# Context turned ahead of time and loaded twice; filter blocks later in ScalarE's order

### What is the reference?

```python
def _L0_xattn_ref(v, k, bias, x1, x2, num_heads):     # v = layernorm(x), x1 = x2 = ctx
    B, D, L = v.shape                                 # 16, 256, 512
    H = D // num_heads                                # 32 groups of 8 rows
    vr, x1r, x2r = (a.reshape(B, H, num_heads, L) for a in (v, x1, x2))
    kv = vr[:, :, :, None, :] * x2r[:, :, None, :, :]
    k_f = jnp.fft.rfft(k, n=2 * L)
    y = jnp.fft.irfft(jnp.fft.rfft(kv, n=2 * L) * k_f[None, :, None, None, :], n=2 * L)[..., :L]
    y = y + kv * bias.reshape(H, num_heads)[None, :, :, None, None]
    return jnp.einsum('bhijl,bhil->bhjl', y, x1r).reshape(B, D, L)

x = x + _L0_xattn_ref(_layernorm(x), k, fside, ctx, ctx, 8)
x = x + _L0_ffn_ref(_layernorm(x), ...)   # shared expert and 64 routed experts, top 6
```

### Which lines change?

The host hands over ctx a second time, in turned order, as `ctx_turned` with one 128 x 512 block per tile. SyncE loads it twice per tile: into `pT`, which GpSimd's products read, and into `cT`, which VectorE's multiplication reads. The transposes of ctx on TensorE and the copy of cT on ScalarE are gone with their semaphores. The plain rows `ct` are still loaded for the skip term. ScalarE makes the filter blocks of the next tile behind the squares of the layer norm, ahead of the second high part, and no longer at the head of its iteration.

```diff
         vT = sb("vT", [P, 2, NC, P])
         cT = sb("cT", [P, 2, NC, P])
+        pT = sb("pT", [P, 2, NC, P])
...
+            def load_turned(h, s):
+                if not among(h, 0, 1):
+                    sp.wait_ge(z_done, (h - 1) * NC)
+                sp.dma_start(cT[:, s, :, :].rearrange("p c n -> p (c n)"), ctx_turned[h]).then_inc(cT_in[s], 16)
+
+            def load_paired(h, s):
+                if not among(h, 0, 1):
+                    sp.wait_ge(kvp_ready, (h - 1) * NC)
+                sp.dma_start(pT[:, s, :, :].rearrange("p c n -> p (c n)"), ctx_turned[h]).then_inc(pT_in[s], 16)
...
             sp.dma_start(filters[:, 2, :], kpad).then_inc(filters_out, 16)
+            load_paired(0, 0)
+            load_turned(0, 0)
             load_rows(1, 1)
+            load_paired(1, 1)
+            load_turned(1, 1)
             sp.dma_start(slot_c[:], c_slot).then_inc(small_in, 16)
             sp.wait_ge(filters_out, 48)
             load_filter(0)
...
                 if not among(h, NT - 3, NT - 2, NT - 1):
                     load_tile(h + 3, 1 - s)
+                if not among(h, 0, NT - 1):
+                    load_turned(h + 1, 1 - s)
+                if not among(h, NT - 2, NT - 1):
+                    load_paired(h + 2, s)
...
                 last.then_inc(vT_ps, 1)
-                for c in range(NC):
-                    last = pe.transpose(TB[:, c * P:(c + 1) * P], ct[:, s, c * P:(c + 1) * P], ident)
-                last.then_inc(cT_ps, 1)
-
...
                     pe.wait_ge(vT_sb, h + 1)
-                    pe.wait_ge(cT_sb, h + 1)
...
                 act.activation(vT[:, s, :, :].rearrange("p c n -> p (c n)"), TA[:, :], ACT.Copy).then_inc(vT_sb, 1)
-                act.wait_ge(cT_ps, h + 1)
-                if not among(h, 0, 1):
-                    act.wait_ge(z_done, (h - 1) * NC)
-                act.activation(cT[:, s, :, :].rearrange("p c n -> p (c n)"), TB[:, :], ACT.Copy).then_inc(cT_sb, 1)
...
                 if nxt:
                     skip_block(h + 1, 1 - s)
-                    filter_blocks(h + 1, 1 - s)
...
                 if nxt2:
                     squares1(h + 2, s)
                 if nxt:
+                    filter_blocks(h + 1, 1 - s)
                     kv_high_part(h + 1, 1 - s, 1)
...
                     pool.wait_ge(vT_sb, h + 1)
-                    pool.wait_ge(cT_sb, h + 1)
+                    pool.wait_ge(pT_in[s], landed(h, s, 16))
...
-                d = cT[:, s, c, :].rearrange("p (b j) -> p b j", j=NH).unsqueeze(3).to_broadcast([P, B, NH, NH])
+                d = pT[:, s, c, :].rearrange("p (b j) -> p b j", j=NH).unsqueeze(3).to_broadcast([P, B, NH, NH])
...
             def times(h, s, c):
+                if c == 0:
+                    dve.wait_ge(cT_in[s], landed(h, s, 16))
...
+def turned(ctx):
+
+    return ctx.reshape(B, NT, NH, NC, P).transpose(1, 4, 3, 0, 2).reshape(NT, P, L)
```

More of the change, by code:

```diff
@@ L56, in build @@
 def build(nc, x, skip, ctx_in, k, gate_w, gate_up, down, sh_gate, sh_up, sh_down,
-          c_sq, c_order, c_slot, out):
+          c_sq, c_order, c_slot, ctx_turned, out):
     xn_rows = nc.dram_tensor("xn_rows", [T + CAP, LP], F32, kind="Internal").ap()
@@ L154, in build @@
         w_ps, w_sb = sem("w_ps"), sem("w_sb")
+        cT_in, pT_in = [sem("cT_in0"), sem("cT_in1")], [sem("pT_in0"), sem("pT_in1")]
         tile_in, filter_in, g_ready = [sem("tile_in0"), sem("tile_in1")], sem("filter_in"), sem("g_ready")
@@ L161, in build @@
         v_ready, w_ready = sem("v_ready"), sem("w_ready")
-        vT_ps, cT_ps, dx_ps, vT_sb, cT_sb = sem("vT_ps"), sem("cT_ps"), sem("dx_ps"), sem("vT_sb"), sem("cT_sb")
+        vT_ps, dx_ps, vT_sb = sem("vT_ps"), sem("dx_ps"), sem("vT_sb")
         kv_ready, conv_done, z_done, o_done = sem("kv_ready"), sem("conv_done"), sem("z_done"), sem("o_done")
@@ L447, in turn_weights @@
             def turn_weights(n):
-                if n == 0:
-                    pe.wait_ge(cT_sb, NT)
-                elif n == 1:
+                if n == 1:
                     pe.wait_ge(sc_ready, NT - 2)
@@ L456, in turn_weights @@
                     pe.wait_ge(z_done, NC * NT)
-                else:
+                elif n:
                     before = max(m for m in range(n) if turn_bank[m] is turn_bank[n])
@@ L1480 @@
     data = [(name, inputs[name]) for name in _INS] + list(constants().items())
+    data.append(("turned", turned(_np.asarray(inputs["ctx_2048"]))))
     for name, value in data:
```

### What does the profiler show before the change?

One profiled execution on the slowest core, in us unless ns is written; L12 is line 12 of the kernel. 1 busy time (PEld: TensorE's weight loads), 2 busy tenths in 40 slices (PEclk: granted clock), 3 DMA queues, 4 the chain that ended last, 5 costly groups with the idle time before them and its releaser, 6 DMA issues.

```text
span 1263.9 us, 17889 instructions
## 1 busy us (share of the span) xinstructions
PE 1150.1 (91%) x5241; PEld 877.6 (69%) x5241; DVE 829.8 (66%) x1369; ACT 548.4 (43%) x1012; POOL 697.2 (55%) x404
## 2 busy tenths in 40 slices
PE   2999999999999999999879999999888989888884
PEld 1777777777777777777768889986555656555552
DVE  1677787778777777877679994645555555545543
ACT  5455555555556555654412222214334443334331
POOL 4988988888898889887030000012433544444342
PEclk8999999999999999999889999999999899889987
DMA  6224423432343244332376344456999999999995
GB/s 198 75 74 121 118 81 102 120 102 81 118 120 100 81 120 120 90 100 69 123 169 198 101 124 121 114 156 179 304 287 287 260 308 293 271 287 277 305 244 86
DMA packets 93402, 204.89 MB, mean 162 GB/s; under 512 B 15495, under 2 KB 24455, under 8 KB 93232
## 3 DMA queue, kind: packets, MB, share of 16 engines
q1 hardware_dynamic: 78256, 168.23, 45.0%
q0 software_dynamic: 15104, 36.16, 12.5%
HBM read 152.65 MB, written 52.22 MB: 162 GB/s over the span
## 4 chain that ended last, share of the span: by engine, by line
PE 57%; DMA 19%; issue 8%; DVE 8%; ACT 4%; POOL 2%; SPq 1%; POOLq 0%; DVEq 0%; ACTq 0%
PE Y L546 10%; PE Y L421 8%; PE Y L423 7%; PE Y L422 7%; DMA out_dram<-o,idx_b 6%; DMA out_dram<-w,idx_b 5%; PE Y L630 4%; DMA stage<-xn_rows,idx_i 4%; PE Y L425 3%; PE OT L564 3%; PE DX L564 3%; PE DX L404 2%; ACT xn L758 2%; PE DX L444 2%; DVE s L1147 2%
## 5 line engine op out<-in xcount | busy, mean ns | idle before, releaser
L970 POOL TENSOR_TENSOR ring<-vT,cT 128x1024 f32<-128x1024 f32 x128 | 249.2, 1957 | 73.5 <-ACT vT L738 38.7
L421 PE MATMUL Y<-split,toep 128*128 128x512 f32 x576 | 250.4, 435 | 10.2 <-POOL split L978 10.2
L1102 DVE TENSOR_TENSOR z<-Y,cT 128x1024 f32<-128x1024 f32 x128 | 156.1, 1220 | 125.1 <-PE Y L425 89.4
L978 POOL TENSOR_TENSOR split<-ring,split 128x1024 fp32r<-128x1024 f32 x96 | 230.0, 2396 | 0.0
L423 PE MATMUL Y<-split,toep 128*128 128x512 f32 x576 | 228.5, 397 | 0.0
L422 PE MATMUL Y<-split,toep 128*128 128x512 f32 x576 | 228.3, 396 | 0.0
L630 PE MATMUL Y<-ring,xT 128*128 128x384 f32 x512 | 203.4, 523 | 14.6 <-DMA ring<-in_L_ffn_down_proj_dram 14.6
L1014 POOL DMA_INDIRECT stage<-xn_rows,idx_i x64 | 68.8, 1075 | 222.7 <-issue 207.4
L546 PE MATMUL Y<-split 128*128 128x384 f32 x768 | 152.0, 347 | 4.2 <-DVE split L1161 4.2
L1107 DVE TENSOR_REDUCE o<-z 128x128 f32<-128x1024 f32 x128 | 154.4, 1206 | 1.1
L546 PEld LDWEIGHTS Y<-split 128*128 128x128 f32 x768 | 137.9, 194 | 7.5 <-DVE split L1161 3.0
(11 more groups left out here) (150 smaller groups left out, 1872.9 us busy)
## 6 DMA issues: line engine op xcount, KB each, us to landing
ring<-_L_ffn_gate_up_proj_dram SPq DMA_DIRECT2D x64, 768.0 KB
ring<-in_L_ffn_down_proj_dram SPq DMA_DIRECT2D x64, 384.0 KB
gr<-filters SPq DMA_DIRECT2D x32, 512.0 KB, 3.8
stage<-in_x_dram SPq DMA_DIRECT2D x32, 256.0 KB, 3.5
stage<-in_ctx_dram SPq DMA_DIRECT2D x32, 256.0 KB, 3.7
x_rows<-stage SPq DMA_DIRECT2D x32, 256.0 KB, 3.2
xn_rows<-xn SPq DMA_DIRECT2D x32, 256.0 KB, 3.3
xT_rows<-xT SPq DMA_DIRECT2D x32, 256.0 KB, 2.8
```

Of the source, the lines that this page charges most:

```text
L421: pe.matmul(y, high, kv[:, s, 0, a, n], start=(a == 0), stop=False)
L970: pool.tensor_tensor(to.rearrange("p (b j i) -> p b j i", i=NH, j=NH), a, d, ALU.mult).then_inc(kvp_ready, 1)
L978: pool.tensor_tensor(kv[:, s, 1, c, :], kvp[c], kv[:, s, 0, c, :].bitcast(F32), ALU.subtract).then_inc(kv_ready, 1)
L1102: dve.tensor_tensor(zz[c % 2].rearrange("p (b j i) -> p b j i", j=NH, i=NH), YY[c % 2][:, :].rearrange("p (b j i) -> p b j i", j=NH, i=NH) ...
```

### How long did it take before?

| what | value |
| --- | --- |
| median of 3 executions | 1262.53 us (1260.92 to 1268.9) |
| the profiled execution | 1266.02 us |
| its span | 1263.9 us |
| mean granted clock of TensorE | 0.96 of full speed |
| 300 to 500 us (within the convolution): PE busy | 197.66 us of 200 |
| the same: PEld, DVE, ACT, POOL busy | 150.07, 154.93, 111.89, 175.63 us |
| the same: granted clock, DMA share | 1.00, 0.35 |

### What was expected?

The prediction took TensorE to bound the convolution stage; 14 us from the ctx transposes and about 4.5 us at the start made 18.5 us in all, giving 1244 us, with a range of 1237 to 1254.

### Did it help?

Slower: a run takes 1.2% more time than it did.

The change made the kernel slower: 1280.66 us (median of 4, 1274.18 to 1283.94) against 1263.79 us for the kernel before on the same chip; the ratio is 1.0123 with a 95% interval of 1.0069 to 1.0176. The profiled execution took 1279.27 us, its span is 1277.3 us.

A forecast was written before the change was run, and what follows sets the result against it.

The forecast's parts named there:

- TensorE bounds the convolution stage: Convolution stage, where the change acts: TensorE is busy 197.7 of 200 us, while VectorE and GpSimd have room.
- The ctx transposes: Convolution tiles: taking four ctx transposes per tile off TensorE saves 0.44 us of a tile, 14 us over 32 tiles.
- The start gives 4.5 us: At the start, products begin near 12 us, not 17.63; first matmul near 19 to 20, not 23.94: about 4.5 us gained.
- The extra loads cost nothing in the steady stage: Steady tiles: two extra loads per tile (0.5 MB) meet DMA engines 35% busy; nothing counted.
- GpSimd's products start about 1.5 us earlier in each tile: Steady tiles: GpSimd's products start some 1.5 us earlier, but TensorE doesn't wait for them; nothing counted.
- The way to the other side: Second norm: filter blocks (1.35 us) delay square root and xn; 1 us per tile returns 31 us, about 1275; slower 0.05.

### Why was the prediction wrong?

The main cause: VectorE's copy of the six best scores (128x6) can't run while a GpSimd product or subtraction runs. Freed from the wait for the filter, GpSimd starts its products earlier in each tile: its 2.4 us subtraction began 5.82 us behind TensorE's skip product in the kernel before and 4.91 us behind it in the changed one, and the copy 5.00 us behind it in both. So the copy comes 0.05 to 0.11 us after the subtraction has begun. It took 2.35 us instead of 0.99 us per tile (300 to 520 us), on the chain that ends in xn, the rows of the second layer norm, for whose transposes TensorE waited 17.2 us in 12 tiles (2.4 before). Written as a reduction, which takes 0.15 us beside the same subtraction, it brought the changed kernel from 1280.66 to 1237.21 us, 43.5 us, and the kernel before from 1264.45 to 1255.12 us, 9.3 us. Of the change's two parts the move of the filter blocks does the harm: made alone in the kernel before it gave 1298.04 us, and undone alone in the changed kernel 1248.93 us.

In sum: without those waits the change gains 17.9 us; the waits grew from 9.3 to 43.5 us, by 34.1 us before rounding; that makes the 16.2 us between 1264.45 and 1280.66 us. The three terms are differences of medians, certain to a few us.

The traces show the exclusion: in the changed kernel every copy taken while GpSimd works ends 0.02 to 0.04 us behind a GpSimd instruction. They don't show the part of the chip that the two engines share. The Trainium skill, "SBUF — State Buffer", section "Who interferes with whom", names it: VectorE and GpSimd share a port pair as an exclusive lock that a copy takes in its two-port mode, and a reduction never does on this chip. The 0.15 us of the reduction against 2.35 us of the copy agree with it.

Point by point:

- TensorE bounds the convolution stage: right as far as it went. With the copy out of the way it is busy 200.0 of 200 us. But the chain through VectorE and ScalarE to xn was nearly as long, and the prediction treated it as a risk in some tiles only.
- The ctx transposes are worth 0.44 us of a tile, 14 us in all: right. Without the waits a tile falls from 17.82 to 17.39 us, 0.43 us.
- The start gives 4.5 us: right. The first filter product came at 19.53 instead of 23.94 us, 4.4 us, though the filter landed later: its first block was made at 18.18 instead of 15.25 us. With the filter blocks put back at the head it came at 26.52 us, since vT again stood behind the filter.
- The extra loads cost nothing in the steady stage: right. With them, and DMA engines 46% busy, TensorE didn't idle between 300 and 500 us.
- GpSimd's products start about 1.5 us earlier in each tile, and this counts for nothing: here the prediction failed. The start moved by 0.9 us, and by the copies' waits that grew with it the changed kernel lost 34.1 us. The earlier start was seen, but it was only asked whether TensorE waits for the products, not what runs beside them. The row that would have told it is the one of VectorE's copy: 128x6 elements, 992 ns on the mean, 153 to 2408 ns by case. Work that small whose time spreads so far is probably held by something, and it stood in the chain of waits (3.7% of it between 350 and 450 us).
- The way to the other side, 1275 us, by filter blocks that hold ScalarE's square root and xn up: near in its number, and in that lucky. A part of it was right, for the moved filter blocks do the harm, and through xn: the move alone took the kernel before from 1264.45 to 1298.04 us. Its mechanism was wrong: ScalarE's square root didn't come late because ScalarE was busy; ScalarE stood idle 2.8 us in each tile waiting for VectorE, and with the copy written as a reduction TensorE's wait for xn was gone, though the filter blocks stayed in their new place. The chance given to it, 0.05, was too small for a chain with 0.2 us of wait per tile (2.4 us in 12 tiles) already visible on TensorE.

### What carries over to other kernels?

Moving one engine's work in time changes what it overlaps with, also where nobody waits for its results. Before such a change, look down VectorE's list for small copies whose time is far above their least, and whose ends fall on the ends of GpSimd's instructions; give them a form that doesn't exclude GpSimd (here a reduction over an axis of length one), first of all on a critical chain. Then an order change can be judged by its own merit: here the gain of some 18 us was real and only hidden.

### What did the runs show of the hardware?

A copy of 128x6 floats on VectorE took 0.15 us alone and up to 2.41 us beside a GpSimd instruction; the wait is booked as VectorE's busy time, with 0.0 us of idle time before it, and in the changed kernel it raised VectorE's busy total by 36.7 us. A reduction of the same size took 0.15 us in every tile. A tensor_scalar of one element per partition between SBUF buffers (the second norm's shift) was not held up: in the changed kernel it took 213 to 215 ns in all 32 tiles, within a GpSimd instruction as in the last tiles, where GpSimd had done its products. The hold can be steady: in the changed kernel the copy met the low part within about 0.1 us in 27 tiles in a row, as both starts kept their distance to the same product of TensorE (the copy's 5.00 us, the low part's 4.89 to 4.94 us), so it doesn't average out over the tiles.
